# A graph network's edge table, built and read from the last row group to the first

### What is the reference?

```python
x = x + gnn(layernorm(x), src, dst, edge_weight, edge_weight_n2, ...)   # x: (6250, 256) f32
x = x + ffn(layernorm(x))                 # the half of the nodes with the highest router weight

def gnn(feat, src, dst, iw, ow, ...):     # 200000 edges, sorted by dst
    h = batchnorm(feat)
    feat_in, feat_out = h @ W_in + b_in, h @ W_out + b_out
    a_in  = segment_sum(feat_in[src]  * iw[:, None], dst)
    a_out = segment_sum(feat_out[dst] * ow[:, None], src)
    xi, hh = concat(a_in, a_out) @ W_x2i + b_x2i, h @ W_h2h
    ... gates: sigmoid, tanh, blend with h ...

# the inputs: src uniform over 0..6249, dst = int(6250 * uniform ** 2), both then sorted by dst,
# so the low nodes have the most edges
```

### What was edited?

Everything that walks the table now goes from the end to the start: key groups are summed and scattered from the last to the first, slots are cleared from slot 51 down, and row groups are read from group 12 down to 0. The number of slots that a key group needs is worked out from its first row instead of its last, and the number of key groups that a row group waits for is the count of those whose last row is at or above its first row. There are 400 key groups instead of 392, so 204,800 places, of which 4,800 have no edge. The four preparations of 128 key groups stand at other places of the loop. The test that decides for the sorting branch (not taken with these inputs) looks at the span from one key group's first edge to the next one's. The branches and renamed indices that are cut from the diff do the same turn of order on TensorE, ScalarE and VectorE.

```diff
@@ -31,7 +31,7 @@
     WE = U * P
     WC = 4
     NW = 8 * (-(-EDGES // (8 * WE)))
-    if NW * WE < EDGES + WE:
+    if NW * WE < EDGES + 8 * WE:
         NW += 8
     NT = NW * U
     FULLW = EDGES // WE
@@ -40,18 +40,23 @@
     TAIL = EDGES - FULLW * WE
     assert CF == WC - 1 and REST < NW - CF * P <= P
     ENTRIES = WC * P * WE
-    SPAN_MAX = 3584
+    OCT = 8
+
+    OCT_MAX = 3584
+    STEP_MAX = (OCT_MAX - OCT) // OCT
     HALF_AT = NODES // 2
-    assert NODES + 1 - HALF_AT < SPAN_MAX
-    OCT = 8
+    assert NODES + 1 - HALF_AT + OCT < OCT_MAX
     NOCT = NW // OCT
 
     SG = 4
     NG = -(-(NODES + NW) // (SG * P))
     SLOTS = NG * SG
+
     RING = 32
-    assert RING % SG == 0 and SLOTS - RING <= RING and (RING - SG) * P == SPAN_MAX
+    assert RING % SG == 0 and SLOTS - RING <= RING and (RING - SG) * P == OCT_MAX
     RINGROWS = RING * P
+    window = lambda p: NW - 1 - p
+    group = lambda j: NG - 1 - j
     BLKS = NPAD // P
     SPARE_AT = RINGROWS * NPAD
     CB = 2
@@ -65,7 +70,7 @@
 
     table = nc.dram_tensor("edge_table", [SPARE_AT + OCT * P, 2], f32, kind="Internal").ap()
     ring_rows = table[0:SPARE_AT, :].rearrange("(r c) k -> r (c k)", c=NPAD)
-    records = nc.dram_tensor("edge_records", [ENTRIES + WE, 4], f32, kind="Internal").ap()
+    records = nc.dram_tensor("edge_records", [ENTRIES + OCT * WE, 4], f32, kind="Internal").ap()
     fo_table = nc.dram_tensor("feat_out_table", [NPAD + P, D], f32, kind="Internal").ap()
     h_table = nc.dram_tensor("h_table", [NPAD, D], f32, kind="Internal").ap()
     hT_table = nc.dram_tensor("hT_table", [NPAD, D], f32, kind="Internal").ap()
...
@@ -426,7 +431,7 @@
         xb_of = lambda s: 16 * (len([b for b in range(BATCHES) if b % 2 == s]) + (BASES > BATCHES and (BATCHES - 1) % 2 == s))
 
 
-        PREP_AT = {0: 0, 8: 1, 12: 2, 16: 3}
+        PREP_AT = {0: 0, 4: 1, 10: 2, 16: 3}
         STATS_AT, AGGR_AT, RSTD_AT, XHAT_AT, SUM_AT = 24, 40, 42, 44, 46
         CENTER_AT, SQ_AT, VAR_AT, CVAR_AT, SCALE_AT = 62, 63, 64, 88, 90
         NODE_AT, NODE_EVERY = 92, 5
@@ -455,7 +460,8 @@
             def clear(s):
                 if s >= 2:
                     credit(s - 2)
-                sp.dma_start(ring_rows[s * P:(s + 1) * P, :].rearrange("p (b n) -> p b n", n=ZW),
+                at = (SLOTS - 1 - s) * P % RINGROWS
+                sp.dma_start(ring_rows[at:at + P, :].rearrange("p (b n) -> p b n", n=ZW),
                              zeros).then_inc(zero_in[s % 4], 16)
 
             sp.wait_ge(edges_in, 16 * 15)
@@ -482,16 +488,18 @@
                 if j >= 2:
                     sp.wait_ge(merge_psum, 2 * (j - 1))
                 for i in range(SG):
-                    at = sp.value_load(base_i[0:1, SG * j + i:SG * j + i + 1], min_val=0, max_val=NPAD)
+                    at = sp.value_load(base_i[0:1, SG * group(j) + i:SG * group(j) + i + 1], min_val=0, max_val=NPAD)
                     sp.dma_start(fo_t[:, i, :], fo_table[bass.ds(at, P), :]).then_inc(fo_in, 16)
 
             load_f_out(0)
             for j in range(NG):
-                v = sp.value_load(needg_i[0:1, j:j + 1], min_val=16, max_val=16 * (U * NOCT + 1))
+                v = sp.value_load(needg_i[0:1, group(j):group(j) + 1], min_val=16, max_val=16 * (U * NOCT + 1))
                 for i in range(OCT):
                     sp.wait_ge(landed[i], v)
+                if j * SG >= RING:
+                    sp.wait_ge(zeroed, 16 * (RING + j - RING // SG + 1))
                 sp.sem_inc(rows_landed, 1)
-                at = j * SG * P % RINGROWS
+                at = group(j) * SG * P % RINGROWS
                 for ch in range(CHUNKS):
                     k, n = j * CHUNKS + ch, blocks_in[ch] * P
                     if k >= TBUF:
@@ -546,7 +554,7 @@
             pool.memset(ones, 1.0).then_inc(const_ready, 1)
             pool.memset(ident, 0.0).then_inc(const_dep, 1)
             pool.memset(upper, 1.0).then_inc(const_dep, 1)
-            pool.iota(limit, pattern=[[SG * P, NG]], base=SG * P, channel_multiplier=0,
+            pool.iota(limit, pattern=[[SG * P, NG]], base=0, channel_multiplier=0,
                       allow_small_or_imprecise_dtypes=True).then_inc(const_dep, 1)
             pool.iota(number, pattern=[[P, WC]], base=0, channel_multiplier=1,
                       allow_small_or_imprecise_dtypes=True).then_inc(const_ready, 1)
@@ -555,7 +563,6 @@
             pool.iota(row_no, pattern=[[P, SLOTS]], base=0, channel_multiplier=1,
                       allow_small_or_imprecise_dtypes=True).then_inc(const_ready, 1)
             pool.wait_ge(const_dep, 3)
-            pool.memset(limit[:, NG - 1:NG], float(NODES + NW)).then_inc(const_ready, 1)
             pool.affine_select(out=ident, in_=ident, pattern=[[-1, P]], compare_op=ALU.not_equal, fill=1.0,
                                base=0, channel_multiplier=1).then_inc(const_ready, 1)
             pool.affine_select(out=upper, in_=upper, pattern=[[1, P]], compare_op=ALU.is_gt, fill=0.0,
@@ -599,14 +606,14 @@
                 pool.wait_ge(final, o + 1)
                 for u in range(U):
                     for i in range(OCT):
-                        w = o * OCT + i
-                        t = w * U + u
+                        p = o * OCT + i
+                        t = window(p) * U + u
                         if u == 0:
-                            if w % 4 == 0:
+                            if p % 4 == 0:
                                 needs = nc.values_load_multi_w_load_instructions(
-                                    need_i[0:1, w:w + 4], engines=[mybir.EngineType.Pool], min_val=16,
+                                    need_i[0:1, window(p + 3):window(p) + 1], engines=[mybir.EngineType.Pool], min_val=16,
                                     max_val=16 * (RING + (SLOTS - RING) // SG))[1]
-                            pool.wait_ge(zeroed, needs[w % 4])
+                            pool.wait_ge(zeroed, needs[3 - p % 4])
                             pool.sem_inc(issued, 1)
                         pool.wait_ge(landed[i], 16 * (U * o + u + 1))
                         pool.indirect_dma_start(table, bass.IndirectOffsetOnAxis(index[:, t:t + 1], 0),
...
@@ -792,7 +800,8 @@
                                          ACT.Copy).then_inc(acc_ready, 1)
                 if j < (SLOTS - RING) // SG:
                     act.wait_ge(zeroed, 16 * (RING + j))
-                    act.dma_start(ring_rows[j * SG * P:(j + 1) * SG * P, :].rearrange("(p i) (b n) -> p (i b) n", p=P, n=ZW),
+                    at = group(j) * SG * P % RINGROWS
+                    act.dma_start(ring_rows[at:at + SG * P, :].rearrange("(p i) (b n) -> p (i b) n", p=P, n=ZW),
                                   zero.unsqueeze(1).to_broadcast([P, SG * 2 * NPAD // ZW, ZW])).then_inc(zeroed, 16)
 
             def take_f_rows(j):
@@ -873,8 +882,8 @@
 
             v.wait_ge(edges_in, 16 * 15)
             v.wait_ge(pads_ready, 5)
-            own(nc.vector.tensor_tensor(spread, dst_r[:, :, WE - 1], dst_r[:, :, 0], ALU.subtract))
-            own(nc.vector.tensor_scalar(spread, spread, float(SPAN_MAX), None, ALU.is_ge))
+            own(nc.vector.tensor_tensor(spread, next_first, dst_r[:, :, 0], ALU.subtract))
+            own(nc.vector.tensor_scalar(spread, spread, float(STEP_MAX), None, ALU.is_ge))
             nc.vector.tensor_tensor(back[:, :, 0:WE - 1], dst_r[:, :, 1:WE], dst_r[:, :, 0:WE - 1], ALU.is_lt)
             own(nc.vector.tensor_tensor(back[:, :, WE - 1], next_first, dst_r[:, :, WE - 1], ALU.is_lt))
             own(nc.vector.tensor_tensor(back[:, :, WE - 1], back[:, :, WE - 1], spread, ALU.max))
...
@@ -951,35 +960,38 @@
             nc.vector.memset(node_h[:, NB - 1, :], 0.0).then_inc(x_pad, 1)
 
 
-            v.wait_ge(const_ready, 7)
+            v.wait_ge(const_ready, 6)
             nc.vector.tensor_scalar(row_half, row_no, 0.5, None, ALU.add)
             nc.vector.scalar_tensor_tensor(pick_key, ident[:, 0:HW], 2048.0, ident[:, HW:P], ALU.mult, ALU.add)
             nc.vector.tensor_tensor(first_row, dst_r[:, :, 0], number, ALU.add)
             own(nc.vector.tensor_tensor(last_row, dst_r[:, :, WE - 1], number, ALU.add))
-            own(nc.vector.tensor_copy(row_slot, last_row))
+            own(nc.vector.tensor_copy(row_slot, first_row))
             own(nc.vector.tensor_scalar(row_slot, row_slot, 7, None, ALU.logical_shift_right))
+            own(nc.vector.tensor_scalar(row_slot, row_slot, -1.0, float(SLOTS - 1), ALU.mult, ALU.add))
             nc.vector.tensor_scalar(need_a, row_slot, 1.0, float(RING), ALU.add, ALU.min)
             own(nc.vector.tensor_scalar(need_bi, row_slot, float(RING - SG), float(SG - RING), ALU.max, ALU.add))
             own(nc.vector.tensor_scalar(need_bi, need_bi, 2, None, ALU.logical_shift_right))
             own(nc.vector.tensor_tensor(need_b, need_bi, need_a, ALU.add))
             own(nc.vector.tensor_scalar(need_a, need_b, 16.0, None, ALU.mult))
```

(25 more changed lines are left out.)

### Where does the old version spend its time?

How to read it: one execution, slowest core, us unless ns; L and a number is a source line. 1 busy time by engine, 2 the same in 40 slices (tenths; PEclk the granted TensorE clock), 3 DMA queues, 4 the chain that set the end, 5 groups by cost and what they waited for, 6 DMA issues and landing times.

```text
span 3810.8 us, 52402 instructions
## 1 busy us (share of the span) xinstructions
PE 3359.7 (88%) x17573; PEld 2584.6 (68%) x17648; DVE 3065.8 (80%) x8229; ACT 559.7 (15%) x1278; POOL 1827.8 (48%) x1796
## 2 busy tenths in 40 slices
PE   2476878699499999999999969999999999999398
PEld 1253434278388888888888858888888888544266
DVE  6889998988398989898998949989898999666611
ACT  1364444400000000000000000000000000111021
POOL 1778877877777777777777710000000000233222
PEclk7587888599799999999999989999999999999599
DMA  9999999553956978788744584444444444433011
GB/s 312 345 334 324 334 324 330 184 167 117 339 160 234 325 248 307 267 288 285 273 145 145 142 81 144 144 144 144 144 142 141 141 136 144 139 121 120 32 34 22
DMA packets 515237, 752.67 MB, mean 198 GB/s; under 512 B 63466, under 2 KB 351712, under 8 KB 514968
## 3 DMA queue, kind: packets, MB, share of 16 engines
q1 hardware_dynamic: 340808, 576.31, 47.2%
q10 hardware_dynamic: 118992, 164.80, 12.4%
q0 software_dynamic: 55168, 8.19, 2.2%
HBM read 378.16 MB, written 371.01 MB: 197 GB/s over the span
## 4 chain that ended last, share of the span: by engine, by line
PE 63%; POOL 16%; issue 9%; DMA 8%; DVE 2%; SPq 1%; POOLq 1%; ACTq 0%; ACT 0%; DVEq 0%
PE bank L1514 28%; PE bank L1527 26%; POOL edge_table L612 13%; DMA edge_table<-work 6%; PE bank L1600 2%; PE bank L1618 2%; DMA work<-edge_table 2%; PE bank L1506 2%; POOL fin L634 1%; POOL fin L642 1%; PE bank L1491 1%; POOLq L606 1%; SPq L466 1%; PE bank L1477 1%; POOL fin L649 0%
## 5 line engine op out<-in xcount | busy, mean ns | idle before, releaser
L1153 DVE STREAM_TRANSPOSE work<-work 32x192 f32<-32x192 f32 (+1 forms) x5200 | 1910.2, 367 | 313.9 <-DMA work<-edge_table 123.8
L612 POOL DMA_INDIRECT edge_table<-payload,index x1568 | 1647.3, 1051 | 576.5 <-issue 542.8
L1514 PE MATMUL bank<-work 128*128 128x256 f32 (+1 forms) x5200 | 1233.4, 389 | 0.0
L1527 PE MATMUL bank<-fin,work 128*128 128x256 f32 x5096 | 1152.6, 379 | 2.8 <-DVE work L1153 2.8
L1514 PEld LDWEIGHTS bank<-work 128*128 128x128 f32 x5200 | 957.8, 192 | 177.8
L1527 PEld LDWEIGHTS bank<-fin,work 128*128 128x128 f32 x5096 | 965.0, 190 | 145.7 <-DVE work L1153 4.5
L1021 DVE TENSOR_SCALAR work<-work,aout 128x512 bf16<-128x512 f32 (+3 forms) x1568 | 497.1, 394 | 54.2 <-PE bank L1387 50.9
L616 POOL MEMSET fin<- 128x128 f32 x1 | 0.2, 206 | 1012.4 <-DVE work L1183 1012.4
L814 ACT ACTIVATE work<-bank 128x256 f32<-128x256 f32 (+1 forms) x325 | 124.2, 382 | 2223.1 <-PE bank L1506 2214.4
L1387 PEld LDWEIGHTS bank<-aout,work 128*128 128x128 bf16 x3920 | 143.7, 101 | 336.8 <-DVE work L1021 289.5
L1387 PE MATMUL bank<-aout,work 128*128 128x6 bf16 x3920 | 162.7, 168 | 179.7 <-DVE work L1021 178.5
(11 more groups left out here) (257 smaller groups left out, 1778.2 us busy)
## 6 DMA issues: line engine op xcount, KB each, us to landing
work<-edge_table SPq DMA_DIRECT2D x312, 1024.0 KB
edge_table<-work SPq DMA_DIRECT2D x32, 6272.0 KB, 43.2
edge_table<-work ACTq DMA_DIRECT2D x5, 25088.0 KB, 113.5
edge_table<-payload,index POOLq DMA_INDIRECT x1568
work<-feat_out_table SPq DMA_DIRECT2D x52, 128.0 KB
work<-edge_table SPq DMA_DIRECT2D x13, 512.0 KB
h_table<-ain ACTq DMA_DIRECT2D x7, 896.0 KB
hT_table<-work ACTq DMA_DIRECT2D x49, 128.0 KB
```

Of the source, the lines that this page charges most:

```text
L612: pool.indirect_dma_start(table, bass.IndirectOffsetOnAxis(index[:, t:t + 1], 0), payload[:, t, :], None).then_inc(landed[i], 16)
L1153: ins = nc.vector.transpose(t_iw[k % 2][s * Q:(s + 1) * Q, 0:nb, 0:TURN, q * Q:(q + 1) * Q].rearrange("p b i r -> p i b r"), t_buf[k % TBU ...
L1514: ins = mm(banks[2 + k % AB][:, f * D:f * D + nb * P], f_rows[:, i, f * P:(f + 1) * P], t[:, i, 0:nb * P, 1], start=i == 0, stop=i == SG - 1)
L1527: ins = mm(banks[4 + i // 2][:, i % 2 * D:(i % 2 + 1) * D], t_iw[k % 2][:, b, i, :], f_in[:, ch * CB + b, :], start=False, stop=last and i ...
```

### How fast was the old version?

| | |
|---|---|
| median of 3 runs | 3792.74 us (3788.55 to 3807.05) |
| the profiled execution | 3812.56 us, span 3810.8 us, mean clock 0.924 |
| busy share of the span | PE 88%, PEld 68%, VectorE 80%, ScalarE 15%, GpSimd 48% |
| the chain that ended last | PE 63%, GpSimd 16%, issue 9%, DMA 8%, VectorE 2% |
| summing within key groups, TensorE L1387 | 3920 matmuls, 55.6 to 760.2 us |
| table groups, TensorE L1514 and L1527 | 1233.4 and 1152.6 us busy |
| scatters, GpSimd L612 | 1568, mean 1051 ns |
| DMA moved | 752.67 MB, mean 198 GB/s |

### What happened to the run time?

The edit cost 3.2% of the run time.

The kernel after takes 3920.66 us (3913.3 to 3931.51) against 3799.89 us (3788.55 to 3809.04) for the kernel before in the runs beside it: ratio 1.0322, with a 95% interval of 1.028 to 1.0364. It is slower.

What follows compares the result with a forecast made beforehand. Key-group stage and clearing gate the table reads, then TensorE bounds the 13 groups. 3793 us, less 86 for two stalls, plus 209 for later reads, gave about 3915 us, range 3715 to 4160 us.

Steps and rivals of the forecast that it cites:

- The table groups start later, by some 209 us: Table reads behind the clearing: some 250 us of clearing lost, so reads start from about 970 us, adding 209 us.
- two bounds: Clearing lost to empty-place scatters: 150 us if eight key groups' overlap (3816 us), 490 us if one after another (4156 us).
- the lower bound: Empty-place scatters of eight key groups overlap during the clearing: 8 steps of 25 us, 150 us lost, 3816 us in all.
- The two stalls go, worth 86 us: TensorE's stalls in the table groups, at 950 to 1010 and 2185 to 2280 us, go: 51 and about 35 us saved.
- The turned order removes the stall before the second table group: Sparse rows come first, group 12 needing about 32 key groups instead of 152, so TensorE's first stall goes, 51 us.
- Eight more key groups, 14 us: Key-group stage: eight more key groups at 1.74 us each cost 14 us.
- The strongest way to a faster kernel: The clearing, with its deep queues, hardly loses rate beside the scatters: reads start at 775 us, time 3721 us.
- 41 us of slack: Before the table reads: clearing fills the DMA until 720 us, the key-group stage ends at about 761 us.

### Why was the prediction right, and where a step of it was off?

The main cause of the slower kernel is the address to which places without an edge are scattered. The change raises them from 704 to 4,800 and, since it goes from the end to the start, scatters them first, while the DMA engines clear the ring. All 512 of an empty key group go to one 8-byte entry. From 100 to 400 us the DMA, busy all the time, moved 48, 64 and 153 GB/s instead of 345, 333 and 325, the clearing ended at about 963 us instead of 720, and TensorE stood idle for 135 us until the table reads, which queue behind the clearing, began. With nothing changed but that the empty places go to 512 different entries, 96 bytes apart, the same kernel took 3729.5 us instead of 3920.7, and the first table group started at 784 instead of 975 us.

- **The table groups start later, by some 209 us.** The prediction took 250 us of lost clearing, reads from about 970 us. The clearing lost 243 us, and the first accumulating matmul came at 975.3 us, 202.7 us later than before.
- **Its price was a guess between two bounds, and the lower bound was mis-sized.** The prediction had 150 us of clearing lost if the scatters of eight key groups overlap, in 8 steps of 25 us, and 490 us if they go one after another. They do overlap: where the scatters of eight key groups are in flight together, a step takes 43 to 46 us, far less than eight times 26 us, and the turned kernel with 392 key groups, so with 5.5 such scatters instead of 37.5, still lost 112 us against 243. But 43 to 46 us is more than the 25 us that the prediction took; only the first step and the last three, with one empty key group, take 26 us. GpSimd's first scatter of each step was issued at 82, 108, 154, 200, 246, 290, 316 and 342 us, and that of the next at 368: 285 us, not 200. Over the windows from 80 to 390 us the DMA moved a mean of 86 GB/s, and 310 x (1 - 86 / 330) = 229 us are lost, most of the 243. The 250 us of the prediction were chosen between the two bounds and not worked out, so that they came within 7 us of the measured 243, and 3915 us within 6 of 3920.66, is luck.
- **The two stalls go, worth 86 us.** The kernel before had TensorE stand still before its second table group (950 to 1010 us) and in part at its last scatters (2185 to 2280 us). Both went, and the table groups' stage got 96.5 us shorter. The first, priced at 51 us, was 53. The second, priced at 35 us, was 43: with the empty places spread and nothing else changed, the old order ended its table groups 42.8 us earlier and took 3765.1 us against 3810.6.
- **The turned order removes the stall before the second table group.** It does, but not it alone: the old order with 400 key groups has no such stall either. There the 608th scatter, the last of the 152 key groups that the second table group needs, was issued at 965 us instead of 992, and TensorE came to that group at 977 us instead of 957. Together these 47 us nearly make up the stall of 53. Why GpSimd was ahead there is not shown.
- **Eight more key groups, 14 us.** In the old order, eight more key groups moved the stage's last matmul from 760.2 to 779.9 us, 20 us. The size is known no better than to some 10 us: with the same 392 key groups and only the empty places spread, that matmul came at 749.7. In the turned order with spread places and 400 key groups it came at 771.3, but in the changed kernel itself at 832.8: the slow DMA held this stage too, by 61 us, which the prediction did not have. That cost nothing, since the clearing ended later still.
- **The strongest way to a faster kernel**, that the clearing hardly loses rate beside these scatters, at 3721 us, did not come about. What it priced is what the turned order is worth without the collision: 3729.5 us measured, ratio 0.979.

The Trainium skill, in "DMA: Bandwidth & Descriptors", section "Issuing engines are not separate DMA queues", says that DMAs started by ScalarE, SyncE or GpSimd run on the same 16 DMA engines and interleave. The trace agrees: scatters that GpSimd issued took the rate from clears that SyncE's queue had issued, 48 against 345 GB/s. The same page of the Trainium skill, in "Rules for kernel authors", wants the indices of one indirect scatter unique, because each duplicate's write goes out on its own and one lands. The trace agrees that each write goes out: the queue of the scatters has 56,192 packets and 8.23 MB with equal and with spread entries alike. Which write lands makes no difference here, since all duplicates carry the same value; what differed was the time.

The scatters do not slow the clears by using up the engines. From 100 to 400 us their own packets took 2.5% of the engines' time, while each packet of the clears took 0.31 us instead of the 0.074 it takes beside spread scatters.

Not settled is why writes to one entry are slow, and why they slow the packets of another queue. Entries 96 bytes apart are cheap and equal entries are dear; no run tried entries side by side, so the size of the region in which writes collide is open.

### What carries over to other kernels?

Filler entries in a scatter need addresses of their own, also when they carry zeros and nobody reads them: here one changed instruction is worth 191 us of 3921 in one order and 45 us of 3811 in the other. When an order is turned, ask what now comes first: scattered last, the same 4,800 empty places made the table groups 128 us longer; scattered first, they cost 191 us, since they sat on a transfer that ran the DMA engines full and gated the next stage. And where reads queue behind a long clearing on one queue, every microsecond that the clearing loses beyond its slack is paid in full: it ended 243 us late with 41 us of slack, and the next stage began 202.7 us late.

### What did the runs show of the hardware that had not been expected?

- The price goes by steps that wait for one another much more than by the number of scatters, as far as two runs can show it: 5.5 scatters of 128 writes to one address, in four steps, cost 112 us of a full DMA, and 37.5 in eight steps cost 243 us. One or two such scatters in flight at a time were enough to bring the DMA down to 69 GB/s from 100 to 200 us. Alone in its step such a scatter holds up the next one of its chain for 26 to 36 us, where ordinary scatters go out 1.3 us apart, eight chains deep, without waiting.
- Beside them the engines themselves waited although the profile shows nothing that they waited for: from 100 to 400 us of the changed kernel TensorE's summing matmul of the key groups (L1401) has such waits of up to 17 us, and VectorE then waited up to 18.8 us for it. With the empty places spread, the longest of them was 0.7 us. The trace doesn't say for what they waited. It lists two queues of instructions on the same DMA engines, so late instructions would fit, and no run tested that.
